# Graph layer: the raw gathers out, periods from step 2 on, ranks by equality, 19 units on TensorE

**Profile.** How to read it: one execution, slowest core, us unless ns; L and a number is a source line. 1 busy time by engine, 2 the same in 40 slices (tenths; PEclk the granted TensorE clock), 3 DMA queues, 4 the chain that set the end, 5 groups by cost and what they waited for, 6 DMA issues and landing times.

```text
span 1591.2 us, 25107 instructions
## 1 busy us (share of the span) xinstructions
PE 1351.1 (85%) x8357; PEld 1050.5 (66%) x8357; DVE 1071.4 (67%) x2596; ACT 559.5 (35%) x1167; POOL 1002.7 (63%) x1043
## 2 busy tenths in 40 slices
PE   0248796999799999799979999979997998899997
PEld 0137574777577777677757777767775777677786
DVE  3998765585858585858575858585857685767530
ACT  2962151333243332333324333334332424242422
POOL 7877777777717777717771777771777177617740
PEclk9779796999889999899989999989998999799998
DMA  8431232323222323122322232322232123212310
GB/s 292 173 101 55 59 116 59 106 69 106 59 63 69 106 69 106 55 65 69 108 58 63 68 105 69 107 55 63 70 106 60 62 69 105 68 52 70 105 48 11
DMA packets 86475, 132.16 MB, mean 83 GB/s; under 512 B 23892, under 2 KB 65496, under 8 KB 82648
## 3 DMA queue, kind: packets, MB, share of 16 engines
q0 software_dynamic: 33024, 67.70, 14.9%
q1 hardware_dynamic: 49110, 61.26, 11.8%
q10 hardware_dynamic: 4226, 1.63, 0.4%
HBM read 117.50 MB, written 13.01 MB: 82 GB/s over the span
## 4 chain that ended last, share of the span: by engine, by line
PE 64%; DVE 18%; POOL 9%; issue 6%; ACTq 2%; ACT 1%; DVEq 1%; DMA 0%; POOLq 0%
PE banks L829 15%; PE banks L795 13%; PE banks L780 8%; POOL ring L613 8%; PE banks L704 7%; PE banks L753 7%; PE banks L814 5%; PE banks L841 5%; DVE onehot L1394 4%; DVE arena L1553 2%; DVE arena L1564 2%; ACTq L1032 2%; DVE arena L1515 1%; DVE banks L1524 1%; DVE arena L1261 1%
## 5 line engine op out<-in xcount | busy, mean ns | idle before, releaser
L613 POOL DMA_INDIRECT ring<-h_table,idx_slot x968 | 930.8, 962 | 510.2 <-issue 294.3
L829 PE MATMUL banks<-dense,w 128*128 128x256 f32 (+1 forms) x1568 | 415.4, 385 | 7.2 <-DMA ring<-h_table,idx_slot 7.0
L829 PEld LDWEIGHTS banks<-dense,w 128*128 128x128 f32 x1568 | 267.8, 193 | 45.7 <-issue 9.0
L780 PE MATMUL banks<-xin,arena 128*128 128x256 f16 (+1 forms) x1666 | 240.5, 277 | 63.4 <-DVE arena L1553 63.3
L1147 ACT CAST arena<-banks 128x512 f16<-128x512 f32 (+1 forms) x425 | 236.2, 579 | 154.1 <-PE banks L780 150.6
L780 PEld LDWEIGHTS banks<-xin,arena 128*128 128x128 f16 (+1 forms) x1666 | 159.1, 99 | 112.2 <-DVE mean_rows L1591 44.6
L704 PE MATMUL banks<-ring,onehot 128*128 x1121 | 217.6, 280 | 6.6 <-issue 3.3
L795 PE MATMUL banks<-arena 128*128 128x257 f16 x1666 | 216.8, 296 | 6.4 <-issue 6.4
L1564 DVE TENSOR_SCALAR arena<-node,qd 128x256 f16<-128x256 f16 x833 | 174.9, 295 | 58.5 <-PE banks L795 56.7
L795 PEld LDWEIGHTS banks<-arena 128*128 128x128 f16 x1666 | 174.4, 105 | 45.2 <-issue 9.8
L1126 ACT ACTIVATE dense<-banks,b2c 128x256 f32<-128x256 f32 (+1 forms) x196 | 93.6, 477 | 238.8 <-PE banks L829 238.8
(11 more groups left out here) (140 smaller groups left out, 1230.5 us busy)
## 6 DMA issues: line engine op xcount, KB each, us to landing
arena<-unit_codes SPq DMA_DIRECT2D x17, 1568.0 KB
ring<-h_table,idx_slot POOLq DMA_INDIRECT x968, 2.5
xin<-in_x_dram SPq DMA_DIRECT2D x6, 1024.0 KB, 12.6
h_table<-xin SPq DMA_DIRECT2D x6, 1024.0 KB, 4.0
tblk<-h_table SPq DMA_DIRECT2D x48, 128.0 KB
xblk<-in_x_dram SPq DMA_DIRECT2D x48, 128.0 KB
out_dram<-dense SPq DMA_DIRECT2D x48, 128.0 KB
arena<-in_x_dram,arena POOLq DMA_INDIRECT x64, 5.7
```

The lines of the kernel that those rows point to most:

```text
L613: nc.gpsimd.indirect_dma_start(out=ring_tiles[:, k * GT + j, 0:2 * D], out_offset=None, in_=table, in_offset=bass.IndirectOffsetOnAxis(ap= ...
L780: mm = nc.tensor.matmul(to, wide_l[0:rows, piece % WSLOTS, k, j, :], tab[0:rows, 2 * g + j, :], start=(j == 0), stop=(j == 1))
L829: mm = nc.tensor.matmul(l3_ps[c][:, 0:w], w2[:, q, c * P:(c + 1) * P], h2T[:, q, 0:w], start=(q == 0), stop=(q == HC - 1))
```

**Timings so far.**

- time, median of 3 runs: 1593.04 us (1590.11 to 1594.77)
- the profiled execution: 1593.56 us, span 1591.2 us
- PE busy: 1351.1 us (85%)
- DVE busy: 1071.4 us (67%)
- POOL busy: 1002.7 us (63%), 968 gathers from the table and 64 from x
- ACT busy: 559.5 us (35%)
- chain that ended last: PE 64%, DVE 18%, POOL 9%, issue 6%
- granted PE clock, whole execution: 0.911
- gathers in the chain between 94 and 264 us: one begins 1.25 us after the other
- full 4-step periods, start of one `sum_unit` to the next: 80.8 to 84.4 us
- full 2-step periods: 73.8 to 74.2 us

**Task.**

```python
h = jnp.maximum(_layernorm(x), 0.0)                     # x: 12500 x 128
agg = segment_sum(h[src], dst, num_segments=12500)      # 200,000 edges, dst sorted
agg = agg / jnp.maximum(deg, 1.0)[:, None]
h1 = jax.nn.relu(agg @ Wg + h @ Ws + bg)                # 128
h2 = jnp.tanh(h1 @ W1 + b1)                             # 512
h3 = jnp.tanh(h2 @ W2 + b2)                             # 512
out = x + h3 @ W3 + b3
```

**Change tried.**

- The 64 gathers from x, their normalising and their one-hots (`raw_segment`, `make_raw_onehot`, `raw_finish`) are gone; all 968 gathers that remain read the table, with their indices straight from `idx_all`, in an unrolled list that waits on `seg_done`.
- 30 blocks (60 steps) are summed from gathers and 19 blocks are units. Periods begin at step 2 in place of step 8: ten of 4 steps and nine of 2, in turn (before: eleven of 4 and six of 2). The three blocks that went through the dense layers ahead of period 0 now do so within the periods.
- src and dst are loaded with 13 x 128 consecutive edges in a partition's row, by two DMAs each in place of three.
- The aggregation of the layernorm's statistics is four operations on 16 rows at once in place of one instruction per row.
- The rank of an edge is the number of earlier edges of its group in its partition (36 x 36 comparisons, added up) plus the group's count in the partitions ahead, in place of a scan over groups and edges; `oh_pay` has the edge outermost, so that `place_chunk` reads it in consecutive elements. The order of DVE's work within a period is changed with it.

```diff
 UCH = 4
 CT = UT // UCH
@@ -49,14 +48,11 @@
 WIDEST = 7
 WSLOTS = 4
 PAIRS_BETWEEN = (1, 1, 2, 1, 1, 2, 1, 2, 1, 1, 2, 1, 1, 2, 1, 2)
-ARENA = 29268
-RAW_AT = 264
...
-            sp.dma_start(raw_idx, src[0:RAWT * P].rearrange("(g p j) -> p g j", p=P, j=GT)
-                         ).then_inc(raw_idx_in, 16)
...
                            allow_small_or_imprecise_dtypes=True).then_inc(iota_ready, 1)
-            nc.gpsimd.iota(base_tab[:], pattern=[[SUB, SUBS]], base=0, channel_multiplier=0,
+            nc.gpsimd.iota(base_tab[:, 0:STEPS], pattern=[[SUB, STEPS]], base=0, channel_multiplier=0,
                            allow_small_or_imprecise_dtypes=True).then_inc(iota_ready, 1)
-            nc.gpsimd.iota(first_row[:], pattern=[[16, SUBS]], base=-15, channel_multiplier=0,
+            nc.gpsimd.iota(base_tab[:, STEPS:SUBS], pattern=[[SUB, SUBS - STEPS]], base=STEPS * SUB - 1, channel_multiplier=0,
                            allow_small_or_imprecise_dtypes=True).then_inc(iota_ready, 1)
...
-            pool.wait_ge(raw_idx_in, 16)
-            for g in range(RAWG):
+            table_whole(pool)
+            pool.wait_ge(turned, 2 * TB)
+
                 for j in range(GT):
                     nc.gpsimd.indirect_dma_start(
-                        out=raw_rows(g)[:, j, :], out_offset=None, in_=x,
-                        in_offset=bass.IndirectOffsetOnAxis(ap=raw_idx[:, g, j:j + 1], axis=0),
-                    ).then_inc(raw_in[g], 16)
-
-            table_whole(pool)
-            pool.wait_ge(turned, 2 * TB)
-
-            def gather_group(g, k):
-
-                for j in range(GT):
-                    nc.gpsimd.indirect_dma_start(
-                        out=ring_tiles[:, k * GT + j, 0:2 * D], out_offset=None, in_=table,
-                        in_offset=bass.IndirectOffsetOnAxis(ap=idx_slot[:, k // 2, k % 2 * GT + j:k % 2 * GT + j + 1], axis=0),
-                    ).then_inc(gathered[k], 16)
-
-            def gather_pair(pair, k):
-
-                wait_alone(pool, idx_ready, pair - RAWG // 2 + 1, issuing)
-                gather_group(2 * pair, k)
-                gather_group(2 * pair + 1, k + 1)
-
-            with pool.Fori(1, GROUPS // RG) as i:
-                for k in range(0, RG, 2):
-                    gather_pair(i * (RG // 2) + k // 2, k)
-            for pair in range(GROUPS // RG * (RG // 2), GROUPS // 2):
-                gather_pair(pair, 2 * pair % RG)
-            wait_alone(pool, idx_ready, GROUPS // 2 - RAWG // 2 + 1, issuing)
-            gather_group(GROUPS - 1, (GROUPS - 1) % RG)
+                        out=ring_tiles[:, g % RG * GT + j, 0:2 * D], out_offset=None, in_=table,
+                        in_offset=bass.IndirectOffsetOnAxis(ap=idx_all[:, g * GT + j:g * GT + j + 1], axis=0),
+                    ).then_inc(gathered[g % RG], 16)
+
+            for pair in range(GROUPS // 2):
+                if pair >= RG // 2:
+                    wait_alone(pool, seg_done, pair - 2, issuing)
+                gather_group(2 * pair)
+                gather_group(2 * pair + 1)
+            wait_alone(pool, seg_done, GROUPS // 2 - 2, issuing)
+            gather_group(GROUPS - 1)
...
-                pe.wait_ge(oblk_ready, PLACE[PERIODS[n - 1][1][0]] if n else 1)
-                nc.tensor.matmul(carry_ps, before16[:], group_count[:, 1:HI + 1], start=True, stop=False)
-                nc.tensor.matmul(carry_ps, upto16[:], group_count[:, 0:HI], start=False, stop=True).then_inc(carry_done, 1)
+                at(pe, oblk_ready, PLACE[PERIODS[n - 1][1][0]] if n else 0)
+                for t in range(UT // 4):
+                    mm = nc.tensor.matmul(carry_ps, before16[:], group_count[:, t, 0:HI], start=(t == 0), stop=(t == UT // 4 - 1))
+                mm.then_inc(carry_done, 1)
 
             def place_chunk(n, c):
 
@@ -751,7 +696,7 @@
                 pe.wait_ge(oh_rank_ready, UCH * n + c + 1)
                 for t in range(CT):
                     mm = nc.tensor.matmul(q_ps, oh_rank[:, c % 2, t],
-                                          oh_pay[:, :, :, c * CT + t].rearrange("p k g -> p (k g)"),
+                                          oh_pay[:, c * CT + t].rearrange("p k g -> p (k g)"),
                                           start=(c == 0 and t == 0), stop=(c == UCH - 1 and t == CT - 1))
                 mm.then_inc(q_done, 1)
                     layer3(third, kt, beside_third)
                 else:
                     kt = k + 1
-                    layer3(unit, kt)
-                    place_chunk(n + 1, 0)
-                    place_chunk(n + 1, 1)
+
+                    def beside_short(slot):
+                        if slot == 9:
+                            place_chunk(n + 1, 0)
+                            place_chunk(n + 1, 1)
+
+                    layer3(unit, kt, beside_short)
...
             pe.wait_ge(weights_in, 16 * 9)
-            for s in range(FIRST):
-                raw_segment(s)
-            turn(0)
-            first_layers(0, 0)
-            pe.wait_ge(lead_ready, 1)
-            segment(5)
-            last_layers(0, 0)
-            turn(1)
-            turn_out(0)
-            first_layers(1, 1)
+            pe.wait_ge(lead_ready, 2)
             carry_groups(0)
-            segment(6)
-            last_layers(1, 1)
-            turn(2)
-            turn_out(1, 1)
             for c in range(UCH):
                 place_chunk(0, c)
-            first_layers(2, 2)
             turn_codes(0)
-            segment(7)
-            last_layers(2, 2)
-            turn(3)
-            turn_out(2)
+            for s in range(EARLY_STEPS):
+                segment(s)
+            turn(0)
             for n in range(UNITS):
                 period(n)
...
-                act.dma_start(stage[:, k, 0:IC - 1, :],
-                              a[0:(IC - 1) * P * P].rearrange("(c q e) -> q c e", q=P, e=P)).then_inc(s, 16)
                 act.wait_ge(stage_padded, k + 1)
-                act.dma_start(stage[0:FULLQ, k, IC - 1, :],
-                              a[(IC - 1) * P * P:E - ODD].rearrange("(q e) -> q e", e=P)).then_inc(s, 16)
-                act.dma_start(stage[FULLQ:FULLQ + 1, k, IC - 1, 0:ODD],
-                              a[E - ODD:E].rearrange("(q e) -> q e", q=1)).then_inc(s, 16)
+                act.dma_start(stage_rows[0:FULLQ, k], a[0:E - ODD].rearrange("(q e) -> q e", e=STRIP)).then_inc(s, 16)
+                act.dma_start(stage_rows[FULLQ:FULLQ + 1, k, 0:ODD], a[E - ODD:E].rearrange("(q e) -> q e", q=1)
+                              ).then_inc(s, 16)
...
+            def take_carry(n):
+
+                act.wait_ge(carry_done, n + 1)
+                at(act, picked_ready, 2 * n)
+                nc.scalar.copy(carry16[:, 0:HI], carry_ps).then_inc(carry_taken, 1)
...
         @block.vector
         def _(dve):
-            nc.vector.memset(stage[:, 0, IC - 1, :], 0).then_inc(stage_padded, 1)
-            nc.vector.memset(stage[:, 1, IC - 1, :], OFF).then_inc(stage_padded, 1)
+            nc.vector.memset(stage_rows[PAD_FROM:P, 0], 0).then_inc(stage_padded, 1)
+            nc.vector.memset(stage_rows[PAD_FROM:P, 1], OFF).then_inc(stage_padded, 1)
             nc.vector.memset(eps[:], EPS / SCALE ** 2)
             nc.vector.memset(ones32[:], 1.0)
             nc.vector.memset(ones_col[:], 1.0)
             nc.vector.memset(q_sb[:], 0.0)
-            nc.vector.memset(hval[:, :, :, D:D + 1], 1.0)
-                for r in range(rows):
-                    ins = nc.vector.bn_aggr(moments[0:p, s, r], stats[0:p, s, r])
-                ins.then_inc(moments_done, 1)
+                halves = [stats[0:p, s, 0:rows, k:k + 2] for k in (1, 4)]
+                nc.vector.tensor_tensor(pair_sums[0:p, s, 0:rows], halves[0], halves[1], ALU.add)
+                nc.vector.tensor_tensor(apart[0:p, s, 0:rows], halves[0][:, :, 0], halves[1][:, :, 0], ALU.subtract
+                                        ).then_inc(spread_done, 1)
+                dve.wait_ge(spread_done, 2 * c + 1)
+                nc.vector.scalar_tensor_tensor(out=variance[0:p, s, 0:rows], in0=apart[0:p, s, 0:rows], scalar=D / 4.0,
+                                               in1=apart[0:p, s, 0:rows], op0=ALU.mult, op1=ALU.mult).then_inc(spread_done, 1)
+                dve.wait_ge(spread_done, 2 * c + 2)
+                nc.vector.tensor_tensor(variance[0:p, s, 0:rows], variance[0:p, s, 0:rows], pair_sums[0:p, s, 0:rows, 1], ALU.add
+                                        ).then_inc(moments_done, 1)
 
...
             def place_edges(n):
 
-                lead = dve.value_load(unit_row[0:1, n:n + 1], min_val=0, max_val=UC - UT)
+                lead = unit_leads[n]
...
-                nc.vector.scalar_tensor_tensor(out=place_ps[:, 0], in0=outside[:], scalar=512.0,
+                nc.vector.scalar_tensor_tensor(out=group_of, in0=outside[:], scalar=512.0,
                                                in1=group_all[:, bass.ds(lead, UT)], op0=ALU.mult, op1=ALU.add
```

(140 more changed lines are left out.)

340 lines of the change are left out of this document (97 added, 243 removed).

**After the run.** Run time went down by 9.3%.

| | before | after |
|---|---|---|
| time, median | 1591.57 us (1589.13 to 1595.08, 10 runs) | 1443.39 us (1439.10 to 1452.16, 9 runs) |
| ratio to before, 95% interval | | 0.9072 (0.9052 to 0.9092) |
| span of the profiled execution | 1591.2 us | 1438.9 us |
| PE busy / DVE busy | 1351.1 / 1071.4 us | 1228.4 / 1020.2 us |
| granted PE clock | 0.911 | 0.951 |

PE was busy 123 us less, though it sums two more units.

The account below looks back on a forecast made before the run. GpSimd was taken to bind the start and PE both kinds of period once DVE's chain is shorter: 215 + 9 x 63 + 8 x 78 + 121 (tail) = 1527 us, range 1492 to 1570.

Parts of the forecast that it names:

- TensorE binds both kinds of period after the change: Full periods: PE already bound 4-step ones; with DVE's chain shortened it binds 2-step ones too, at 63 us.
- The forecast of VectorE's part: 2-step period: scan and strided reduction fall away, other work moves behind the first ranks; place_chunk begins about 13 us sooner.
- two more full periods cost more than the start brings: First unit's sum to last: 17 periods for 15, if unchanged 1322 us for 1186; first sum at 215, before 267 to 284.
- the start: Before the first unit's sum: table near 67 us, step 5's gathers done near 200, sum at 215; GpSimd binds.
- TensorE's busy time in a period: Full periods: PE's work falls only by the contiguous placing's saving, giving 63 us for 2-step periods, 78 for 4-step.
- some 4 us: place_chunk's 36 matmuls of 98 strided columns, 3.52 us per 18: saving expected in each period from contiguous reading.
- the tail: From the last full period's sum to the end: stays at 121 us.
- what in VectorE's chain mattered: 2-step period: scan (3.9 us) and strided reduction (3.5 us) go, work moves behind the first ranks; together about 13 us.

**Why the prediction was wrong in size, and right in direction.**

**The cause of the gain.** With the new start and the 19 units kept, but the ranks made as before (scan, old order, strided reading), the kernel took 1644.8 us, 53 us more than the kernel before. Three things in the periods turn that into 1443.4. TensorE reads `oh_pay`, the moving operand of the placing matmuls, in consecutive elements: 100.7 us, from 1644.8 to 1544.1, in a kernel where only the addresses that TensorE reads were changed (it leaves out the right assignment of edges to ranks). The scan is replaced by comparisons: 6.1 us, to 1538.0. And the order of the work is changed: VectorE makes the ranks ahead of the second step and of most node matching and takes three of the four code pieces (`match_codes`) before it finishes the unit, and TensorE places two chunks inside layer 3 of the 2-step periods: 94.6 us, to 1443.4. The layout and the order have about equal parts. Put back into the changed kernel, the strided reading alone costs 98.7 us, so its price hardly depends on the rest.

**Right: TensorE binds both kinds of period after the change.** It was said that VectorE holds up the 2-step period and that TensorE would bind it afterwards. In a 56.35 us period it is busy 52.91 us, and the one-hots of the ranks are there 4.8 us before it asks. The forecast of VectorE's part held as well: placing was to begin about 13 us sooner, and it begins 49.3 us into the period in place of 62.5. With the old order alone the wait is back and the kernel takes 1538.0 us. One thing is now close behind TensorE: the chain after has DMAs in 9% of its length (0% before), 6.6% of it in the load of a unit's codes (8 to 9 us each), which runs beside the sum; TensorE waits for what VectorE makes from it, 13.4 us in the whole run.

**Right: two more full periods cost more than the start brings.** This was put at 1322 against 1186 us for unchanged periods, with 69 us gained at the start. With the ranks made as before, 1299.9 against 1186.0 us were measured, and 63 us at the start. The 22 us less are periods of 72.4 and 81.0 us where 74 and 82 were taken (the kernel before has 74.0 and 82.5); which of the kept parts of the change makes them shorter was not run apart.

**Right: the start.** The table was expected near 67 us, the last gather of period 0 near 200 and the first unit's sum at 215. The first gather from the table starts at 70.06 us, the last that period 0 needs lands at 204.84, and the sum starts at 218.90. GpSimd's gathers, 1.25 us apart, are the chain from 70 to 201 us. Of the 65 us that the sum starts sooner than before, some 24 come from the earlier table (its first gather in the chain stood at 94 us) and some 39 from fewer gathers between it and the sum.

**The step that failed: TensorE's busy time in a period, and with it the period's length.** It was to fall by "some 4 us" and nothing else, which gave 63 us for a 2-step period and 78 for a 4-step one. It fell by 10.0 us (62.93 to 52.91) and by 8.0 (78.21 to 70.24). The nine 2-step periods average 57.0 us (56 to 59) and the eight 4-step ones 74.0, by the starts of the sums in the timeline. That is 9 x 6 + 8 x 4 = 86 us of the 88 that the span lay under the forecast; the start (+4) and the tail (114.9 in place of 121, -6) nearly cancel. Two terms were missing:

1. TensorE's busy time before was taken as work that stays: 62.93 us in a 2-step period, less 4. But it contained work at half the clock. The granted clock of that window was 0.87 and stood at 0.50 from the placing on, behind 6.7 us without work, and the 8 matmuls of layer 4 that come between the placings took 3.44 us where they take 1.73 at 2.4 GHz. The strided placing around them is not the reason: with the strided reading alone put back they take 1.73 too. Without the wait they are fast: the same kind of period has 52.91 us of busy time at a clock of 1.00. With only the order put back, the clock is 0.95, layer 4 takes 3.54 us and the busy time is 55.76. So shortening VectorE's chain paid twice, in the wait and in the pace of what follows. Layer 4, layer 2 and the matmuls of `gather_pairs` give 3.5 of the 10.0 us in the 2-step period (1.8, 1.1 and 0.6); in the 4-step one layer 2 gives 1.6 (8.3 to 6.7 us), and with only the order put back it takes 7.6 again.
2. The strided placing was priced by its matmuls alone, "some 4 us" a period. They save 6.86 - 1.64 = 5.2 us, and the sum behind them speeds up too, by 1.4 to 1.6 us a period: with only the strided reading put back, its first 72 matmuls take 9.1 to 10.9 us, otherwise 8.13, and the mean period grows by 5.6 us (65.0 to 70.6).

**Also wrong: what in VectorE's chain mattered.** The prediction named the scan (3.9 us) and the strided reduction (3.5 us) beside the reordering, as if both had their share. In the old order, replacing the scan by comparisons is worth 6 us of the whole, and the order of the work is worth 95; the scan in the new order was not run. The comparisons have another part, which the prediction left out: they let `hits`, the one-hots of the edges' source groups, lie with the edge outermost, so that VectorE writes and TensorE reads `oh_pay` consecutively. With the scan's layout and a contiguous `oh_pay`, VectorE's two writes took 8.66 us each in place of 2, and the kernel (old order) took 1728.7 us, where the comparisons bring it to 1538.0; with the comparisons' layout and a strided `oh_pay`, the writes took 8.0 us each and the kernel (new order) 1677.4 us.

The Trainium skill, page "SBUF — State Buffer", section "Door 1: The DMA port swizzle", says that the memory has 16-byte lines, that at least two hits in a line are needed for full bandwidth, and that every access that crosses to a new line pays; it gives no price. The traces agree for both engines: elements 72 bytes apart cost TensorE 187 ns for 98 columns (3.36 / 18) in place of 46 (0.82 / 18), and writes of 1764 float16 elements 72 and 196 bytes apart cost VectorE 8.0 and 8.66 us in place of 2.

What stays open: the three parts of the reordering (ranks ahead of the second step; code pieces ahead of the unit's finish; two chunks placed inside layer 3) were not run apart. Why the granted clock falls behind the strided placing, while TensorE has hardly a wait, was not isolated either: it is 1.00 during the placing and 0.50 in the first 2.12 us of the sum.

**What to carry to other kernels.**

Busy time in a stretch with a granted clock below 1.00 is not all work: before pricing a period by it, compare the same group of matmuls elsewhere, and count the half-speed ones as part of what comes before them: here a wait in one case, a strided operand in the other. When a small matmul reads a tile across its layout, look at who writes it: a layout that is consecutive for both sides can be worth more than the operation that was replaced to get it. And within a fixed list of work, what another engine waits for comes first, and what nobody waits for yet fills in behind it.

**What the runs showed of the hardware that was not expected.**

- VectorE's writes across a layout: for 1764 float16 elements 8.0 us when they are 72 bytes apart, where the same operation takes 1.99 us in a row, and 8.66 us when they are 196 bytes apart, where it takes 2.02: a factor of four.
- TensorE's reading across a layout: 18 matmuls of 98 float16 columns take 3.36 us when the columns are 72 bytes apart and 0.82 us in a row, both at a granted clock of 1.00. At 0.50 the strided ones take hardly longer (3.52 and 3.34 us, kernel before), while 9 consecutive ones take 0.92 us (old order alone).
- TensorE's granted clock also fell without a wait: with only the reading of `oh_pay` made strided, the window of a 4-step period had TensorE busy 77.80 of 80.74 us and a granted clock of 0.96, the changed kernel's 70.24 of 73.47 and 1.00, and the first 72 matmuls of the sum that follows the placing ran slower (9.79 us against 8.13), with a granted clock of 0.50 at its start.
